# Early waits, counts in registers and a new order around a division in a fused attention and feed-forward kernel

**Profile.** One profiled execution on the slowest core, in us unless ns is written; L12 is line 12 of the kernel. 1 busy time (PEld: TensorE's weight loads), 2 busy tenths in 40 slices (PEclk: granted clock), 3 DMA queues, 4 the chain that ended last, 5 costly groups with the idle time before them and its releaser, 6 DMA issues.

```text
span 1628.3 us, 89556 instructions
## 1 busy us (share of the span) xinstructions
PE 1536.7 (94%) x36698; PEld 1267.4 (78%) x36698; DVE 1302.9 (80%) x1945; ACT 1289.3 (79%) x2058; POOL 1235.0 (76%) x954
## 2 busy tenths in 40 slices
PE   7898689999999999999999999999999999999986
PEld 3575578888888888888888888888888888888865
DVE  5475758888888888888888888888888888888853
ACT  5596657889788888887888888888788897888863
POOL 2201847889988889889889888889888899888841
PEclk9798789999999999999999999999999999999999
DMA  3000224322334223324233243322342223322221
GB/s 133 1 0 1 50 52 114 72 66 62 73 94 112 67 64 75 94 58 116 70 75 72 76 112 77 75 71 54 94 118 72 67 62 72 94 70 67 65 68 37
DMA packets 75874, 116.88 MB, mean 72 GB/s; under 512 B 17311, under 2 KB 27293, under 8 KB 74909
## 3 DMA queue, kind: packets, MB, share of 16 engines
q1 hardware_dynamic: 75804, 116.12, 28.5%
HBM read 19.17 MB, written 1.05 MB: 12 GB/s over the span
## 4 chain that ended last, share of the span: by engine, by line
PE 72%; DVE 11%; issue 8%; POOL 5%; ACT 2%; DVEq 1%; DMA 0%; POOLq 0%; ACTq 0%; SPq 0%
PE ps L705 11%; PE ps L981 9%; PE ps L822 8%; PE ps L825 7%; PE ps L826 7%; DVE norm L1693 6%; PE ps L907 5%; PE ps L956 5%; PE ps L1003 3%; PE ps L694 2%; POOL arena L477 2%; PE ps L1005 2%; PE ps L1004 2%; DVE arena L1724 2%; POOL arena L468 1%
## 5 line engine op out<-in xcount | busy, mean ns | idle before, releaser
L468 POOL TENSOR_TENSOR arena<-arena 128x1024 f32<-128x1024 f32 x192 | 457.7, 2384 | 38.7 <-DVE arena L1684 25.2
L477 POOL TENSOR_TENSOR arena<-arena,rnorm 128x1024 f32<-128x1024 f32 x192 | 361.9, 1907 | 80.6 <-ACT rnorm L1280 80.2
L705 PE MATMUL ps<-cst,arena 64*128 64x64 f32 x6656 | 289.8, 229 | 35.3 <-DVE arena L1724 7.9
L705 PEld LDWEIGHTS ps<-cst,arena 64*128 64x128 f32 x6656 | 247.8, 140 | 95.0 <-issue 83.8
L1269 ACT ACTIVATE arena<-ps 128x1024 f32<-128x1024 f32 x192 | 197.1, 1027 | 106.5 <-DVE arena L1684 104.9
L1680 DVE TENSOR_TENSOR arena<-ps,rope 128x1024 f32<-128x1024 f32 x192 | 234.1, 1219 | 27.4 <-PE ps L826 26.3
L1684 DVE TENSOR_TENSOR arena<-ps,rope 128x1024 f32<-128x1024 f32 x192 | 232.9, 1213 | 0.0
L825 PE MATMUL ps<-wqkv_lo,x_hi 128*128 128x512 f32 x576 | 230.0, 399 | 0.0
L826 PE MATMUL ps<-wqkv_hi,x_hi 128*128 128x512 f32 x576 | 229.6, 399 | 0.0
L1693 DVE TENSOR_REDUCE norm<-arena 128x16 f32<-128x1024 f32 x192 | 228.2, 1208 | 0.2 <-ACT arena L1269 0.2
L822 PE MATMUL ps<-wqkv_hi,x_lo 128*128 128x512 f32 x576 | 201.5, 431 | 0.6 <-issue 0.6
(11 more groups left out here) (164 smaller groups left out, 2952.3 us busy)
## 6 DMA issues: line engine op xcount, KB each, us to landing
v_sb<-v_nat SPq DMA_DIRECT2D x576, 130.0 KB
v_sb<-v_nat SPq DMA_DIRECT2D x192, 65.0 KB
wqkv_sb<-wqkv SPq DMA_DIRECT2D x6, 1536.0 KB, 6.5
v_sb<-v_sb SPq DMA_DIRECT2D x96, 65.0 KB
wo_sb<-wo SPq DMA_DIRECT2D x6, 512.0 KB, 3.9
w_sb<-w SPq DMA_DIRECT2D x6, 341.0 KB
x<-xT SPq DMA_DIRECT2D x1, 1024.0 KB, 5.1
scl<-scales SPq DMA_DIRECT2D x6, 128.0 KB, 6.2
```

What stands on the lines that cost most here:

```text
L468: pool.tensor_tensor(t_cos[:, m, j, :], t_cos[:, m, j, :], t_sin[:, j, :], ALU.add)\
L477: pool.tensor_tensor(x, x, rnorm[:, H * j:H * j + H].unsqueeze(2).to_broadcast([P, H, D]), ALU.mult).then_inc(s[done], 1)
L705: mm = pe.transpose(ps[0:width, bank + t, 64 * c:64 * c + 64], src[r], ident[r, r], tile_position=(64 * t, 0))
```

**Starting point.**

| what | value |
|---|---|
| time, median of 3 | 1622.84 us (1622.05 to 1630.04) |
| the profiled execution's own time | 1630.08 us |
| its span | 1628.3 us |
| TensorE busy (matmul) | 1536.7 us, 94% |
| VectorE busy | 1302.9 us, 80% |
| ScalarE busy | 1289.3 us, 79% |
| GpSimd busy | 1235.0 us, 76% |
| chain that ended last, TensorE | 72% |
| chain, VectorE | 11% |
| chain, issue | 8% |
| mean granted TensorE clock | 0.977 of full speed |

**Reference program.**

```python
for i in range(DEPTH):                                   # 6
    x = attn_layer(shift_tokens(x), Wqkv[i], q_scale[i], k_scale[i], Wo[i]) + x
    x = ffn_layer(shift_tokens(x), ln_g[i], ln_b[i], W1[i], b1[i], W2[i], b2[i]) + x
# attn_layer: qkv = x @ Wqkv (16 heads of 64); q, k = l2norm * scale, rotary;
#   windows of 32 rows that see 64 keys: softmax(8 q k^T + mask) v; then @ Wo
# ffn_layer:  xn = (x - mu) / sqrt(var + 1e-5) * g + bln; a, gate = split(xn @ W1 + b1)
#   (a * gelu(gate)) @ W2 + b2
```

**Change tried.** On TensorE, several waits move from the point of use to two places in the slot: its start, and the point after the second projection of v. Waits that another wait implies are dropped (those on `roped`, most of `centred`, some of `attend`), and with them increments of `pe_waited`. Counts of 19 waits are put into registers of their own at two places (`hold`). The matmul of the mean now stands between the third value tile and the first two, and waits for two gates instead of three. ScalarE takes the square ahead of the gates 2 and 1, and gate 2 ahead of gate 1. VectorE takes the division `normalise(g - 1, 1, 1)` ahead of the second sum of squares and the guard. The rest of the diff writes the same counts with `at`.

```diff
+class Slot:
+
+    def __init__(self, register, by=0):
+        self.register, self.by = register, by
+
+    def __add__(self, more):
+        return Slot(self.register, self.by + more)
+
+    def __sub__(self, less):
+        return Slot(self.register, self.by - less)
+
+    @property
+    def value(self):
+        return self.register + self.by
...
+            HELD_FIRST = ((1, -3), (1, -2), (1, -1), (2, -1), (2, 1), (4, -3), (4, -2), (4, 0), (4, 3), (4, 4),
+                          (288, -160))
+            HELD_SECOND = ((2, 0), (2, 2), (3, -7), (3, -6), (4, -1), (4, 2), (4, 6), (288, 0))
+            held = {}
+            registers = {key: ctx.enter_context(pe.register(f"held_{key[0]}_{key[1] + 400}"))
+                         for key in HELD_FIRST + HELD_SECOND}
+
+            def hold(pair, counts):
+
+                if isinstance(pair, Slot):
+                    for times, plus in counts:
+                        place = registers[times, plus]
+                        pe.reg_add(place, pe.snap(times * pair.register), CREDIT + plus)
+                        held[times, plus] = pe.snap(place, min_val=1, max_val=1 << 15)
+
+            def value(pair):
+                return pair if isinstance(pair, int) else pair.value
+
+            def at(pair, times, plus):
+
+                if isinstance(pair, int):
+                    return CREDIT + times * pair + plus
+                plus += times * pair.by
+                if (times, plus) in held:
+                    return held[times, plus]
+                return CREDIT + times * pair.register + plus
+
             def q(pair, m):
 
-                n = 2 * pair + m
-                pe.wait_ge(s["x_split"], CREDIT + 2 * n + 2)
-                pe.wait_ge(s["wq_ready"], CREDIT + n + 1)
-                if m:
-                    pe.wait_ge(s["o_normed"], CREDIT + 2 * n - 6)
-                else:
-                    pe.wait_ge(s["p_copied"], CREDIT + n - 2)
+                pe.wait_ge(s["x_split"], at(pair, 4, 2 * m + 2))
+                pe.wait_ge(s["wq_ready"], at(pair, 2, m + 1))
+                if m == 0:
+                    pe.wait_ge(s["p_copied"], at(pair, 2, m - 2))
                 project_in(m, 0, 2 * Q_PAIR[m]).then_inc(s["q_proj"], 1)
...
-            def q_read(n):
-
-                pe.wait_ge(s["roped"], CREDIT + 4 * n + 2)
-                pe.wait_ge(s["squared"], CREDIT + 2 * n + 1)
-
-            def k_read(n):
-                pe.wait_ge(s["roped"], CREDIT + 4 * n + 4)
-                pe.wait_ge(s["squared"], CREDIT + 2 * n + 2)
+            def read(pair, m, j):
+
+                pe.wait_ge(s["squared"], at(pair, 4, 2 * m + j + 1))
+
+            def early_first(pair, att):
+
+                pe.wait_ge(s["q_scaled"], at(pair, 2, 1))
+                pe.wait_ge(s["k_scaled"], at(pair, 2, 1))
+                if att:
+                    pe.wait_ge(s["v_moved"], at(pair, 16 * 18, -16 * 10))
+                    pe.wait_ge(s["p_copied"], at(pair, 2, -1))
+                    pe.wait_ge(s["exped"], at(pair, 4, 0))
+                    pe.wait_ge(s["f_log"], at(pair, 1, -2))
+                    read(pair, 1, 1)
+
+            def early_second(pair, att):
+
+                pe.wait_ge(s["q_scaled"], at(pair, 2, 2))
+                pe.wait_ge(s["k_scaled"], at(pair, 2, 2))
+                pe.wait_ge(s["exped"], at(pair, 4, 2))
+                if att:
+                    pe.wait_ge(s["v_moved"], at(pair, 16 * 18, 0))
+                    pe.wait_ge(s["p_copied"], at(pair, 2, 0))
 
             def turn_k(pair, m, ff=True):
 
-                n = 2 * pair + m
-                pe.wait_ge(s["k_scaled"], CREDIT + n + 1)
                 if m == 0:
-                    pe.wait_ge(s["att_done"], CREDIT + pair - 1)
+                    pe.wait_ge(s["att_done"], at(pair, 1, -1))
                 elif ff:
-                    pe.wait_ge(s["f_prod"], CREDIT + 3 * (pair - LAG) + 3)
+                    pe.wait_ge(s["f_prod"], at(pair, 3, 3 - 3 * LAG))
                 else:
-                    q_read(n + 1)
+                    read(pair, m + 1, 0)
                 pe.sem_inc(s["pe_waited"], 1)
...
             def masks_after(pair):
 
-                pe.wait_ge(s["q_copied"], CREDIT + 2 * pair + 2)
-                pe.wait_ge(s["k_copied"], CREDIT + 2 * pair + 2)
+                pe.wait_ge(s["q_copied"], at(pair, 2, 2))
+                pe.wait_ge(s["k_copied"], at(pair, 2, 2))
                 pe.sem_inc(s["pe_waited"], 1)
...
             def turn_p(pair, m, bank=None):
 
-                n = 2 * pair + m
-                pe.wait_ge(s["centred"], CREDIT + 2 * n + 2)
-                pe.wait_ge(s["exped"], CREDIT + 2 * n + 2)
-                if bank is None:
+                if bank is not None:
+                    pe.wait_ge(s["exped"], at(pair, 4, 2 * m + 2))
+                    pe.sem_inc(s["pe_waited"], 1)
+                else:
                     bank = 2 * PT_PAIR[m]
                     if m:
-                        pe.wait_ge(s["q_copied"], CREDIT + n + 2)
+                        pe.wait_ge(s["q_copied"], at(pair, 2, m + 2))
+                        pe.sem_inc(s["pe_waited"], 1)
                     elif not isinstance(pair, int) or pair < SLOTS - 1:
-                        k_read(n + 2)
-                pe.sem_inc(s["pe_waited"], 1)
+                        read(pair, m + 2, 1)
+                        pe.sem_inc(s["pe_waited"], 1)
...
             def attend(pair, m, g, bank=None):
 
 
-                n = 2 * pair + m
-                if g == 0:
-                    pe.wait_ge(s["v_moved"], CREDIT + 16 * (18 * pair + 8 + 10 * m))
-                    pe.wait_ge(s["p_copied"], CREDIT + n + 1)
                 if bank is None:
                     bank = 2 * A_PAIR[m][g]
-                    if m:
-                        if g == 0:
-                            pe.wait_ge(s["v_copied"], CREDIT + n + 3)
+                    if (m, g) != (0, 1):
+                        if m == 0:
+                            pe.wait_ge(s["f_done"], at(pair, 1, -2))
+                        elif g == 0:
+                            pe.wait_ge(s["v_copied"], at(pair, 2, m + 3))
                         else:
-                            pe.wait_ge(s["o_normed"], CREDIT + 2 * n + 1)
-                    elif g == 0:
-                        q_read(n + 3)
-                        pe.wait_ge(s["f_done"], CREDIT + pair - 2)
-                    else:
-                        k_read(n + 3)
-                        pe.wait_ge(s["f_log"], CREDIT + pair - 1)
-                pe.sem_inc(s["pe_waited"], 1)
+                            pe.wait_ge(s["o_normed"], at(pair, 4, 2 * m + 1))
+                        pe.sem_inc(s["pe_waited"], 1)
+                elif g == 0:
+                    pe.wait_ge(s["v_moved"], at(pair, 16 * 18, 16 * (8 + 10 * m)))
+                    pe.wait_ge(s["p_copied"], at(pair, 2, m + 1))
+                    pe.sem_inc(s["pe_waited"], 1)
...
             def turn_o(pair, m, bank=None):
 
-                n = 2 * pair + m
-                pe.wait_ge(s["o_normed"], CREDIT + 2 * n + 2)
+                pe.wait_ge(s["o_normed"], at(pair, 4, 2 * m + 2))
                 if bank is None:
                     bank = 2 * OT_PAIR[m]
                     if m:
-                        pe.wait_ge(s["p_copied"], CREDIT + n + 2)
+                        pe.wait_ge(s["p_copied"], at(pair, 2, m + 2))
...
-            def values(f, ahead=True):
+            def value_2(f, ahead=True):
 
                 if ahead:
-                    q_read(2 * f + 8)
+                    read(f + 4, 0, 0)
                 else:
-                    pe.wait_ge(s["p_copied"], CREDIT + 2 * f + 6)
+                    pe.wait_ge(s["p_copied"], at(f, 2, 6))
                 up(ps[:, 2, 0:N], 0, 2).then_inc(s["f_value_up"], 1)
+
+            def values_01(f):
                 up(ps[:, 3, 0:N], 0, 0)
                 up(ps[:, 3, N:2 * N], 0, 1).then_inc(s["f_value_up"], 1)
...
             def slot(g, att=True, norm=True, ff=True, ahead=True):
+                hold(g, HELD_FIRST)
+                early_first(g, att)
                 turn_q(g, 0)
                 if att:
                     attend(g - 1, 0, 0)
...
+                hold(g, HELD_SECOND)
                 v(g, 1)
+                early_second(g, att)
                 if ff:
-                    values(g - LAG, ahead)
+                    value_2(g - LAG, ahead)
                 if norm:
-                    pe.wait_ge(s["f_gated"], CREDIT + 3 * (g - LAG) + 3)
+                    pe.wait_ge(s["f_gated"], at(g, 3, 2 - 3 * LAG))
                     mean_of_parts("f_x_parted", g - 2, 6, "f_mean")
+                if ff:
+                    values_01(g - LAG)
...
                     gate(g - LAG, 0, ps[:, 7, 0:N], 1)
-                    gate(g - LAG, 1, ps[:, 7, N:2 * N], 1)
                 if ahead:
                     square_of(g + 1, 0, 0)
                 if ff:
```

(71 more changed lines are left out.)

**Predicted.** TensorE was taken to set the loop's time, idle only in short gaps. Closing four of them was summed as 7.7 + 8.8 + 11.5 + 6 = 34 us, giving 1589 us, with a range of 1570 to 1613 us.

**Outcome.** Faster: a run takes 0.9% less time than it did.

The kernel takes 1610.86 us (median of 5, 1609.08 to 1615.6) where the kernel before takes 1624.24 us (5 runs): a ratio of 0.991, 95% interval 0.9887 to 0.9934. It is faster by 13 us, where 34 us were forecast. The profiled execution took 1614.77 us.

The account below looks back on a forecast made before the run.

Parts of the forecast that it names:

- 46 turns: In the loop, one turn of 29.21 us was read and its gains counted 46 times, 1343 us, for 34 us.
- The forecast's line on how it could go wrong: TensorE's loop: an unmet early wait or register updates draining the queue lose 0.7 us in each of 46 turns, 1655 us.
- The wait of the turn of the attention output (turn_o) for VectorE's division: TensorE at turn_o(1): one row sum now follows the division, so this gap should vanish, 7.7 us in the loop.
- "Issue" ahead of the masks: TensorE before the mask matmuls: its queue works through counts; registers and fewer waits return most of 8.8 us.
- The square's 0.25 us: Value projection on TensorE: ScalarE's square before the second gate saves about 0.25 us a turn, 11.5 us in all.
- q's first matmuls: q's first two take 0.66 us, k's 0.45 us; a third of 19 us, from counts worked out in place, goes: 6 us.
- The four terms that were priced: Gaps of TensorE in the loop: turn_o's wait 7.7, masks' issue 8.8, value projection 11.5, q's first matmuls 6 us; sum 34 us.

**Why the forecast had the direction and missed the size.**

The forecast was 1589 us (1570 to 1613), a gain of 34 us from 0.74 us in each of 46 turns; 1610.86 us was measured, 13 us less than before. The main cause of the shortfall is that 14 of the 46 turns, the fourth, seventh and eighth of the layers, gained nothing or lost, while the 32 others, here called plain, gained 0.62 us each in the median. The eighth lost by a wait moved ahead of its time, the fourth and seventh in part by the new place of VectorE's division. That 0.62 us is near the forecast's 0.74 us is luck, as the terms behind it mostly failed.

- **"46 turns" was the step that failed.** One plain turn was read and taken 46 times. 32 x 0.62 us is 19.8 us. The eighth turns lost 0.89 us each (4.5 us over five), the fourth 0.24 us (four of them), the seventh 0.05 us. Had these 14 gained 0.62 us as well, 14 us more would have been saved; most of the rest of the shortfall, 5.5 us, is the 0.12 us by which a plain turn gained less than the 0.74 us.
- **The waits put ahead were taken as long met.** In the eighth turn GpSimd splits weights for 2.37 us ahead of scaling q and k, and the wait for the scaling, moved ahead of the value matmuls, held TensorE for 2.3 to 2.45 us. With these two waits back at their use the eighth turns took 29.74 us in place of 30.78 us. The forecast's line on how it could go wrong named a wait put ahead that is not yet met, but priced it alike in all turns; it sits in one turn of eight.
- **The other two turns met limits of ScalarE, which the division's new place tightened.** Its layer loop's branch (2.98 us in the trace at 752 us) in the fourth turn, and a weight rounding ahead of the copy of v in the seventh, had had slack before. TensorE came 0.4 to 0.5 us sooner and waited, while ScalarE came 0.5 and 0.1 us later, behind a VectorE that now stands still 0.29 us for attend ahead of the early division. With only the division's old order restored, the fourth turns took 28.76 us in place of 29.32 us and the seventh 28.94 us in place of 29.26 us, 3.8 us over these nine. That the branch and the rounding set what is left over a plain turn is read from the trace; no run removed them.
- **The wait of the turn of the attention output (turn_o) for VectorE's division was sized at 0.2 us a turn and was worth more.** From the second half's masks to turn_o a plain turn went from 2.06 to 1.68 us. But the division's place, to which it was put down, is not needed for it: with the division back it is 1.74 us, with the square's and mean's order back 1.86 us, with both back 2.21 us. The earlier mean and gates bring VectorE's products, and so the division, ahead by themselves: with the division's old order the division starts 14.42 us after a plain turn's first masks, with the old mean and gates as well 14.79 us.
- **"Issue" ahead of the masks was read as register work, 8.8 us to be won.** It is the wait for ScalarE's copy of k: the masks start 0.10 us after that copy's end in each of 33 turns, before and after. It grew from 7.2 to 13.9 us in 1100 us, since attend ends 0.3 us sooner in the turn and the copy only 0.1 us. With every count worked out in place again a plain turn took 28.65 us, only 0.07 us more.
- **The square's 0.25 us came and went again.** From v's projection to the value tile a plain turn gained 0.12 us, and from there to attend it lost 0.18 us, as the copy of v stands behind both late gates: it starts 8.66 us after the turn's first masks where it was 8.45 us (800.39 - 791.73 and 809.70 - 801.25).
- **q's first matmuls stayed at 0.66 us**, so the 6 us put down for them are nil.
- **What made up for these terms was not in the sum.** Three gaps between turns and attends shrank by 0.16, 0.22 and 0.18 us. The four terms that were priced brought 0.1 us a plain turn (0.38 us for turn_o, nothing for q, a loss of 0.06 us around the square and of 0.22 us ahead of the masks) where 0.74 us were put down.

Where the gain came from: with the three orders alone, TensorE's waits as before, the kernel took 1617.18 us (ratio 0.993, 0.9913 to 0.9948), and with TensorE's waits and counts alone 1628.96 us (1.0023, 1.0007 to 1.004). The orders, though named last in the change, carry most of it; the moved waits add 0.21 us to a plain turn on top of them, nearly all of it in the gap ahead of the slot's last turn, and give much of that back in the eighth.

**What to carry to other kernels.**

A wait may be moved ahead only if it is met in the turn where the engine waited for is latest; look at every turn of a period, above all where weights change, and not at one plain turn times the count. When a wait is closed, ask which engine comes next at that place: here two of ScalarE's copies and its branch were within half a microsecond. When work is put ahead on one engine, it may have to wait there, and all behind it with it, so follow the delay to the engines that wait for that: the division put ahead cost the fourth and seventh turns more (3.8 us) than it brought in the plain ones (0.07 us in each of 32, 2.2 us), as the other two orders had brought it in time already. An "issue" gap should be held against the ends of the other engines' instructions just before it, as a wait for several semaphores can look like idle work of the queue.

**What the runs showed of the hardware.**

- **A short stall can cost twice.** In four kernels' profiles TensorE stood idle 2.3 to 2.5 us ahead of the value tile in 20 eighth turns in all, and in 7 of them the granted clock then was 0.50 (1.2 GHz) for 3.4 us; after 2.7 us, with no count held in a register, in 4 of 5, for 3.4 to 6.8 us. Matmuls of 256 columns then followed each other at 0.21 to 0.22 us in place of 0.12 us, and such a turn took about 32 us in place of 31 us. None of the five stalls in the changed kernel's profile had it. The Trainium skill, "TensorE: Matmul & The Clock Gate", Part 1, says that a gate passes only some of the clock's pulses, by how busy TensorE has been recently; the two levels in the records agree.
- **A loop's branch is not always cheap.** ScalarE's jump back over the whole layer took 2.6 us before and 2.98 us after (761.07 to 763.67 and 752.04 to 755.02 us), while its inner loops took 0.07 to 0.26 us. The records of the instruction queue, which do not name the engine, show a load of 8 KB inside each gap, at 762.2 and 753.5 us. The Trainium skill, "Runtime: NRT & Kernel Launch", Instruction fetch mechanics, says that a taken branch to a target outside the loaded window must fetch it before execution goes on; the loads inside the gaps agree.
